# Spectral convolution: column transform with 65 streamed cosine and sine columns, transposes as 64-row tiles

## What was changed

The transform along h streams 65 columns (33 cosines and 32 sines of the frequencies 0 to 32) in place of 128 (a real and an imaginary column for each of 64 frequencies). The real and imaginary rows' products go to two overlapping places of the bank, so each quarter bank holds 63 columns of one kind, two shared columns and 63 of the other. VectorE forms the positive and negative frequencies by sums and differences as it builds the blocks. The spectrum's layout follows; its copy is three instructions in place of one. The transposes are two of 64 rows each in place of one of 128 rows, and ScalarE copies two banks with one instruction. VectorE's loop over the spectrum's rows is unrolled.

```diff
@@ -51,8 +51,9 @@
 ROOT_AT, SPECTRUM_AT = 7, (11, 12, 13, 15)

 
-T_FW, T_GH, T_EH, T_EW, T_ID, T_MASK = 0, 256, 768, 1280, 1536, 1664
-T_ALL = 1696
+WAVES = 2 * MODE + 1
+T_FW, T_GH, T_EH, T_EW, T_ID, T_MASK = 0, 256, 516, 1028, 1284, 1412
+T_ALL = 1444

 
 def constant_table():
@@ -65,8 +66,10 @@
     kh = np.concatenate([np.arange(MODE), np.arange(R - MODE, R)])
     q = np.arange(P)
     h = (2 * CHUNK * (q // CHUNK) + DUO * (q % DUOS) + q // DUOS % DUO)[:, None] + np.arange(2)[None, :] * CHUNK
-    b = 2 * np.pi * ((h[:, :, None] * kh) % R) / R
-    g = np.stack([np.stack([np.cos(b), -np.sin(b)], 2), np.stack([np.sin(b), np.cos(b)], 2)], 2)
+    b = 2 * np.pi * ((h[:, :, None] * np.arange(MODE + 1)) % R) / R
+    cos, sin = np.cos(b), np.sin(b)
+    g = np.stack([np.concatenate([cos[:, :, :MODE], -sin[:, :, 1:MODE], cos[:, :, MODE:], sin[:, :, MODE:]], 2),
+                  np.concatenate([-sin[:, :, MODE:], cos[:, :, MODE:], cos[:, :, :MODE], sin[:, :, 1:MODE]], 2)], 2)
     t[:, T_GH:T_EH] = g.reshape(P, -1)
     back = (BAND * np.arange(R // BAND)[None, :] + np.arange(BAND)[:, None]).reshape(-1)
     d = 2 * np.pi * ((kh[:, None] * back) % R) / R
@@ -111,7 +114,7 @@

         ring = sb("ring", [P, XSLOTS, CELL])
         work = sb("work", [P, 2, C * P])
-        spectrum = sb("spectrum", [P, KH, KP, N, 2])
+        spectrum = sb("spectrum", [P, KH, 2, KP, N])
         const = sb("const", [P, T_ALL])
         ones = sb("ones", [P, P])
         w_lin = sb("w_lin", [C, C])
@@ -362,10 +365,11 @@
                                psum[:, k % 2, :].rearrange("p (h c) -> p c h", c=C)).then_inc(rows_w_copied, 1)

             def copy_rows_h(n):
-                for f in range(FILLS):
-                    act.wait_ge(turned, FILLS * n + f + 1)
-                    nc.scalar.copy(rows_h[:, :, 4 * f:4 * f + 4],
-                                   psum[:, TURN_BANKS[f % 4], :].rearrange("p (c m) -> p m c", c=4)).then_inc(rows_h_copied, 1)
+                for i in range(FILLS // 2):
+                    act.wait_ge(turned, FILLS // 2 * n + i + 1)
+                    bank = TURN_BANKS[2 * (i % 2)]
+                    nc.scalar.copy(rows_h[:, :, 8 * i:8 * i + 8].rearrange("p (g m) c -> p g m c", g=2),
+                                   psum[:, bank:bank + 2, :].rearrange("p g (c m) -> p g m c", c=8)).then_inc(rows_h_copied, 1)

             def take_root(n):
                 act.wait_ge(var_ready, n + 1)
@@ -375,8 +379,11 @@

                 act.wait_ge(fh_done, 4 * n + b + 1)
                 act.wait_ge(chan_ready, n + 1)
-                nc.scalar.activation(spectrum[:, :, 4 * b:4 * b + 4, ds(n, 1), :].rearrange("p k q n r -> p q (n r) k"),
-                                     psum[:, 4 + b, :].rearrange("p (q r k) -> p q r k", q=4, r=2),
+                bank = psum[:, 4 + b, :].rearrange("p (q j) -> p j q", q=4)
+                for r in range(2):
+                    nc.scalar.activation(spectrum[:, 0:KH - 1, r, 4 * b:4 * b + 4, n], bank[:, (WAVES * r):(WAVES * r) + KH - 1, :],
+                                         ACT.Identity, scale=chan[:, 0:1])
+                nc.scalar.activation(spectrum[:, KH - 1, :, 4 * b:4 * b + 4, n], bank[:, KH - 1:KH + 1, :],
                                      ACT.Identity, scale=chan[:, 0:1]).then_inc(spectrum_copied, 1)

             for k in range(CHUNKS):
@@ -533,23 +540,34 @@
             find_scale_of_image(N - 1)

 
-            dve.wait_ge(turned, FILLS * N)
+            dve.wait_ge(turned, FILLS // 2 * N)
             nc.vector.memset(blocks.rearrange("p b q v k n r -> p (b q v k n r)"), 0.0).then_inc(blocks_cleared, 1)
             dve.wait_ge(spectrum_copied, 4 * N)
-            nc.vector.tensor_tensor(spectrum[0:C, 0, 0, :, 0], spectrum[0:C, 0, 0, :, 0], dc_all[0:C, :], ALU.add
+            nc.vector.tensor_tensor(spectrum[0:C, 0, 0, 0, :], spectrum[0:C, 0, 0, 0, :], dc_all[0:C, :], ALU.add
                                     ).then_inc(blocks_cleared, 1)
             dve.wait_ge(blocks_cleared, 2)
-            with dve.Fori(0, 8) as it:
+            def combine(rows, k, sign, out):
+
+                if k == 0 or k == MODE:
+                    even = spectrum[rows, k + k - (k > 0), :, :, :]
+                    nc.vector.tensor_scalar(out[:, :, 0, :, 0], even[:, 0], 1.0, None, ALU.mult)
+                    nc.vector.tensor_scalar(out[:, :, 0, :, 1], even[:, 1], 1.0, None, ALU.mult)
+                    nc.vector.tensor_scalar(out[:, :, 1, :, 0], even[:, 1], -1.0, None, ALU.mult)
+                    return nc.vector.tensor_scalar(out[:, :, 1, :, 1], even[:, 0], 1.0, None, ALU.mult)
+                even, odd = spectrum[rows, k, :, :, :], spectrum[rows, MODE - 1 + k, :, :, :]
+                add, sub = (ALU.add, ALU.subtract) if sign > 0 else (ALU.subtract, ALU.add)
+                nc.vector.tensor_tensor(out[:, :, 0, :, 0], even[:, 0], odd[:, 1], add)
+                nc.vector.tensor_tensor(out[:, :, 0, :, 1], even[:, 1], odd[:, 0], add)
+                nc.vector.scalar_tensor_tensor(out[:, :, 1, :, 0], even[:, 1], -1.0, odd[:, 0], ALU.mult, sub)
+                return nc.vector.tensor_tensor(out[:, :, 1, :, 1], even[:, 0], odd[:, 1], add)
+
+            for it in range(8):
                 for s in range(8):
                     dve.wait_ge(mix_done, 8 * it + s + 1)
-                    kh = 4 * it + s if s < 4 else 4 * it + MODE + s - 4
+                    k, sign = (4 * it + s, 1) if s < 4 else (MODE - 4 * it - (s - 4), -1)
                     for half in range(2):
                         rows = slice(C * half, C * (half + 1))
-                        z = spectrum[rows, kh, :, :, :]
-                        b = blocks[rows, s % 4, :, :, half, :, :]
-                        nc.vector.tensor_scalar(b[:, :, 0], z, 1.0, None, ALU.mult)
-                        nc.vector.tensor_scalar(b[:, :, 1, :, 0], z[:, :, :, 1], -1.0, None, ALU.mult)
-                        ins = nc.vector.tensor_scalar(b[:, :, 1, :, 1], z[:, :, :, 0], 1.0, None, ALU.mult)
+                        ins = combine(rows, k, sign, blocks[rows, s % 4, :, :, half, :, :])
                     ins.then_inc(blocks_ready, 1)

 
@@ -614,7 +632,7 @@
             def along_w(n, two, turned_out=False):

                 if turned_out:
-                    pe.wait_ge(rows_h_copied, FILLS * n - 2)
+                    pe.wait_ge(rows_h_copied, FILLS // 2 * n - 1)
                 if two:
                     pe.wait_ge(rows_w_copied, CHUNKS * n + 2 * two)
                 for g in range(2):
@@ -634,24 +652,29 @@
             def turn(n):

                 pe.wait_ge(rows_w_copied, CHUNKS * (n + 1))
-                for f in range(FILLS):
-                    if f >= 4:
-                        pe.wait_ge(rows_h_copied, FILLS * n + f - 3)
-                    for c in range(4):
-                        ins = nc.tensor.transpose(psum[:, TURN_BANKS[f % 4], c * P:(c + 1) * P], rows_w[:, 4 * f + c, :], ident)
+                for i in range(FILLS // 2):
+                    if i >= 2:
+                        pe.wait_ge(rows_h_copied, FILLS // 2 * n + i - 1)
+                    for c in range(8):
+                        for g in range(2):
+                            rows = slice(C * g, C * (g + 1))
+                            ins = nc.tensor.transpose(psum[:, TURN_BANKS[2 * (i % 2) + g], C * c:C * (c + 1)],
+                                                      rows_w[rows, 8 * i + c, :], ident[rows, rows])
                     ins.then_inc(turned, 1)

             def along_h(n, q):

                 if q == 0:
-                    pe.wait_ge(rows_h_copied, FILLS * (n + 1))
-                for half in range(2):
-                    for ri in range(2):
+                    pe.wait_ge(rows_h_copied, FILLS // 2 * (n + 1))
+                for ri in range(2):
+                    for half in range(2):
                         for odd in range(2):
                             m = half * 2 * KW + ri * KW + 2 * q + odd
-                            ins = nc.tensor.matmul(psum[odd * C:(odd + 1) * C, 4 + q // 4, (q % 4) * P:(q % 4 + 1) * P],
+                            at = (q % 4) * P + ri * (P - WAVES)
+                            ins = nc.tensor.matmul(psum[odd * C:(odd + 1) * C, 4 + q // 4, at:at + WAVES],
                                                    rows_h[:, m, :], gh[:, half, ri, :],
-                                                   start=(half, ri) == (0, 0), stop=(half, ri) == (1, 1))
+                                                   start=(half, ri) == (0, 0), stop=(half, ri) == (1, 1),
+                                                   skip_group_check=True)
                 if q % 4 == 3:
                     ins.then_inc(fh_done, 1)
                 if q in (1, 2):
```

## The computation

```python
def _L0_conv_ref(x, w0, w1, res_w, res_b):        # m = 32, r = 256
    res = jnp.einsum('nhwi,io->nhwo', x, res_w) + res_b
    xt = jnp.transpose(x, (0, 3, 1, 2))
    x_ft = jnp.fft.rfft2(xt, s=(r, r), norm='ortho')
    blk0 = x_ft[:, :, :m, :m]
    blk1 = x_ft[:, :, r - m:, :m]
    W0 = w0[..., 0] + 1j * w0[..., 1]
    W1 = w1[..., 0] + 1j * w1[..., 1]
    out0 = jnp.einsum('nixy,xyio->noxy', blk0, W0)
    out1 = jnp.einsum('nixy,xyio->noxy', blk1, W1)
    # out0 and out1 go into the same corners of an empty spectrum, out_ft
    y = jnp.fft.irfft2(out_ft, s=(r, r), norm='ortho')
    y = jnp.transpose(y, (0, 2, 3, 1))
    return jax.nn.silu(y + res)

x = x + _L0_conv_ref(_gn(x), w0, w1, res_w, res_b)   # _gn: group norm, 32 groups
```

## Where the time went without the edit

| what | value |
|---|---|
| median of 3 runs (lowest to highest) | 1513.0 us (1509.14 to 1513.45) |
| the profiled execution's own time | 1509.97 us |
| its span in the profile | 1508.2 us |
| busy share of the span: PE, PEld, DVE, ACT | 87%, 58%, 71%, 34% |
| DMA busy share, 120 to 340 us, in four windows | 0.94, 0.96, 0.96, 0.89 (then 0.96 from 340 to 380 us) |
| DMA busy share, 400 to 420 us, around a turn | 0.74 |
| last load of x issued; first products with the weights | 436.9 us; 484.5 us |
| TensorE's granted clock, 120 to 380 us; 520 to 700 us | 0.97 to 1.00; 0.50 |

### Its profile

How to read it: one execution, slowest core, us unless ns; L and a number is a source line. 1 busy time by engine, 2 the same in 40 slices (tenths; PEclk the granted TensorE clock), 3 DMA queues, 4 the chain that set the end, 5 groups by cost and what they waited for, 6 DMA issues and landing times.

```text
span 1508.2 us, 51788 instructions
## 1 busy us (share of the span) xinstructions
PE 1318.2 (87%) x23090; PEld 874.5 (58%) x23090; DVE 1066.7 (71%) x2219; ACT 512.6 (34%) x716; POOL 54.3 (4%) x58
## 2 busy tenths in 40 slices
PE   4899999999998555553699999999999999999997
PEld 1445545545547444443466676766666676666664
DVE  4788887987985422222078888888888878888886
ACT  1324423423424100000244444444444444444432
POOL 0000000000000000000400100101001010000000
PEclk9999999999999655555799999999999999999999
DMA  9999989989987999999759999999999999999996
GB/s 318 329 306 301 318 287 308 315 277 306 313 273 197 319 310 309 308 309 290 225 185 358 359 392 363 379 369 361 385 358 383 371 359 388 362 357 364 366 369 258
DMA packets 415363, 490.32 MB, mean 325 GB/s; under 512 B 11594, under 2 KB 281930, under 8 KB 415178
## 3 DMA queue, kind: packets, MB, share of 16 engines
q1 hardware_dynamic: 404010, 470.75, 94.4%
q0 software_dynamic: 2464, 8.40, 2.4%
q10 hardware_dynamic: 8704, 8.39, 1.7%
HBM read 344.89 MB, written 142.61 MB: 323 GB/s over the span
## 4 chain that ended last, share of the span: by engine, by line
PE 62%; DMA 11%; SPq 10%; DVE 8%; ACT 5%; issue 3%; POOL 0%; DVEq 0%; ACTq 0%; POOLq 0%
PE psum L718 17%; PE psum L730 15%; PE psum L741 10%; PE psum L705 9%; SPq L255 7%; PE psum L627 6%; DMA ring<-x 6%; DVE cells L466 6%; DMA ring<-w 4%; SPq L222 3%; ACT work L367 3%; PE psum L652 3%; PE psum L692 2%; ACT spectrum L378 1%; DVE early L466 1%
## 5 line engine op out<-in xcount | busy, mean ns | idle before, releaser
L576 DVE TENSOR_TENSOR ring<-psum,ring 128x512 f32<-128x512 f32 x512 | 329.3, 685 | 141.4 <-PE psum L741 135.6
L420 ACT ACTIVATE work<-psum 128x1024 f32<-128x1024 f32 x256 | 248.6, 1022 | 390.7 <-PE psum L730 390.5
L570 DVE STREAM_TRANSPOSE work<-ring 128x2048 f32<-128x2048 f32 x128 | 294.6, 2302 | 57.4 <-PE psum L718 42.6
L466 DVE BATCH_NORM_STATS2 cells<-ring 128x6 f32<-128x256 f32 x800 | 263.6, 410 | 66.7 <-DMA ring<-x 66.6
L627 PE MATMUL psum<-ring,const 64*64 64x512 f32 x2048 | 245.0, 618 | 37.1 <-ACT work L361 19.2
L718 PE MATMUL psum<-work,w_cur 32*64 32x512 f32 x4096 | 268.3, 603 | 1.4 <-issue 0.7
L730 PE MATMUL psum<-const,spectrum 64*128 64x256 f32 x2048 | 250.3, 384 | 0.0
L741 PEld LDWEIGHTS psum<-const,work 64*128 64x128 f32 x4096 | 158.2, 138 | 117.2 <-issue 103.0
L692 PE MATMUL psum<-ring,work 128*32 128x64 f32 x4096 | 115.8, 297 | 105.7 <-DMA ring<-w 82.1
L730 PEld LDWEIGHTS psum<-const,spectrum 64*128 64x128 f32 x2048 | 187.4, 189 | 20.8 <-issue 1.6
L741 PE MATMUL psum<-const,work 64*128 64x64 f32 x4096 | 175.6, 225 | 1.5 <-DVE ring L576 1.5
(11 more groups left out here) (54 smaller groups left out, 471.2 us busy)
## 6 DMA issues: line engine op xcount, KB each, us to landing
ring<-x SPq DMA_DIRECT2D x256, 512.0 KB, 8.5
ring<-x SPq DMA_DIRECT2D x128, 1024.0 KB, 9.9
out<-ring SPq DMA_DIRECT2D x128, 1024.0 KB, 7.2
ring<-w SPq DMA_DIRECT2D x128, 512.0 KB, 7.6
mixed_modes<-work ACTq DMA_DIRECT2D x32, 256.0 KB
work<-mixed_modes POOLq DMA_DIRECT2D x16, 512.0 KB, 9.9
const<-table SPq DMA_DIRECT2D x1, 848.0 KB, 4.7
spare<-table SPq DMA_DIRECT2D x4, 0.0 KB
```

The costliest lines, as they stand in the source:

```text
L420: nc.scalar.activation(tail_cell[u % 2][:, :, i:i + 3:2, :].rearrange("p m r q -> p r m q"), psum[:, 2 * i:2 * i + 2, :].rearrange("p r (m ...
L466: ins = nc.vector.bn_stats(target[:, g, :], rows[:, :, :, 2 * g:2 * g + 2])
L570: nc.vector.transpose(xt[u % 2], x_flat[u % USLOTS]).then_inc(xt_ready, 1)
L576: ins = nc.vector.tensor_tensor(row, psum[:, bank, :], row, ALU.add)
```

## Measured

Change in run time: -0.85%.

| | before | changed |
|---|---|---|
| median of 6 runs each (lowest to highest) | 1511.78 us (1508.6 to 1515.64) | 1499.39 us (1496.71 to 1503.84) |
| ratio of the times, 95% interval | | 0.9915 (0.9897 to 0.9933) |
| busy PE, PEld, DVE, ACT, us in the profile | 1318.2, 874.5, 1066.7, 512.6 | 1261.7, 815.7, 1108.2, 510.5 |

The kernel is 12 us faster. The table has two profiles of the changed kernel; the first is of its slowest run (1503.84 us). In the table a "scale" is VectorE's last instruction for an image's scale; the seventh comes after the eighth image's third macro.

The account below looks back on a forecast made before the run. The prediction took a once-an-image loop through VectorE's scale, ScalarE's copies, along_w, along_h, the turn and the refill to bound the first stage; 5.6 + 3 - 1, about 8 us saved, gave 1505 us, range 1493 to 1513.

Parts of the forecast that it names:

- The loop, and the slack beside it: First stage: a loop returning once an image, about 57 us, sets the pace; only two of eight along_h bursts lie on it.
- The burst, 1.9 to about 1.5 us: One along_h burst of 32 records: taken between 28 ns a record for streaming and a weight-load floor of 54 ns.
- Two bursts in seven images, 5.6 us: First-stage loop: two shortened along_h bursts in each of seven images were to save 5.6 us.
- Along_h after the last image, 3 us: The along_h run behind the last image, 11.53 us long, was to give about 3 us.
- Faster transposes bring nothing: The turn: ScalarE's copies pace it as much as TensorE, 0.97 us for two banks either way, so no gain.
- About 1 us lost once to the spectrum copies and the block building: Ahead of the first product: three spectrum copies for one and longer block building cost about 1 us once, later hidden.
- The slower outcome named, two-bank copies at 1.4 us: ScalarE's strided two-bank copies: seven on the loop cost 3 us more in each of eight images, about 1533 us.

## Afterwards

### Why the prediction held in its direction and range, and where its steps missed

The forecast was 1505 us, in a range of 1493 to 1513; the kernel took 1499.39 us (1511.78 before), and in a second measurement 1496.6 us beside the same 1511.78 (ratio 0.9895). The main cause of the gain is the shorter column transform. With it alone, the turn as before, the kernel gained 8 us (ratio 0.9947, 0.9928 to 0.9966), and with the turn too 12 us (0.9915). The main reason that it is no more is the loop through the scale: about 70 us of TensorE work were taken out of the first stage (along_h from 127.3 to about 75 us, the transposes from 61.9 to 44.0), and most of that was never on the path. Of what the loop itself became shorter, the clock took most back.

- **The loop, and the slack beside it: right.** The forecast said that the first stage is set by a loop from VectorE's scale through ScalarE, the last along_w, the turn, the refill and VectorE's next macro, with only two of an image's eight along_h bursts on it. When four of the other bursts were done twice, the kernel took 1502.82 us (ratio 0.9918, as without it), although TensorE got 28 us more to do. When ScalarE's spectrum copies were moved behind the copies that the last along_w needs, the period fell from 55.7 to 53.4 us and the ratio to 0.9812 (0.9788 to 0.9837). Part of that is the clock (below), which came back with the shorter wait.
- **The burst, 1.9 to about 1.5 us: this term was mis-sized.** It fell to 1.08 us (32 records, 34 ns each). The step that failed was the floor: the forecast read the loads' 54 ns a record (111.2 us by 2,048) as a cost of its own, untouched by the change, and put the burst near it. With 65 streamed columns the same loads of 64 columns were busy for 32 ns a record (65.0 us by 2,048). Their busy time had followed the matmuls that they run beside, so it was no floor. What sets the 34 ns, where the forecast had 28 for the streaming alone, no run shows. The Trainium skill, "TensorE: Matmul & The Clock Gate", section "LDWEIGHTS (loading the stationary operand)", has a load take its columns divided by 1.2 GHz, 53 ns for 64. The row of before agrees with it, the 32 ns after do not, as a rate; the measurement decides. The Trainium skill, "TensorEngine Tiling (Array Packing)", section "Key Properties", says that different tiles can load and multiply in parallel, and along_h's loads alternate between two column halves: the 32 ns agree with that.
- **Two bursts in seven images, 5.6 us: near by luck.** Between the first and the seventh scale the profiles show 2.9 us in one and 5.4 us in the other. At 0.82 us a burst it would have been 11.5 us. From the end of an image's last along_w to the next refill the loop became 1.9 us shorter (19.6 to 17.6 us): 1.4 us by the bursts, of which the one ahead of the turn left the path, and the rest by the turn, which the forecast had at nothing. Over six periods that is 11.6 us, and the slower clock took 8.6 and 8.3 us of it back.
- **Along_h after the last image, 3 us: near.** By the forecast's own 1.5 for 1.9 us it would have been 2.4. The long run went from 11.53 to 7.81 us, and the seventh scale to the first product from 37.5 to 33.2 and 33.4 us. It is on the path while it is long: with two passes added there the kernel took 17.5 us more (1514.11 against 1496.6 us, 12.9 us of them in this stretch of the traces), though with one pass added the time did not grow (ratio 0.9909, 0.9873 to 0.9944), which stays open. In one profile of the changed kernel the chain ahead of the first product runs through VectorE's scale and ScalarE's copies, in the other still through along_h, so a still shorter one would bring little.
- **"Faster transposes bring nothing", so the turn at nothing: wrong.** With the turn put back, transposes and copies together, the kernel lost some 5 us (ratio 0.9947 against 0.9915); the chains have half a microsecond of it in each image. ScalarE does pace the turn, as forecast: the transposes wait 14.5 us for its copies. But the copies became cheaper: two banks in one instruction take 59.5 us in all (64 copies, 0.93 us each), one bank at a time 63.7 us (128 copies, 1.00 us for two). The forecast took 0.97 us for both from two rows, and those rows were too coarse for it. The Trainium skill, "ScalarE: Activation LUTs", section "What ACT_TABLE_LOAD costs", gives an ACTIVATE with immediate scale and bias a fixed 186 ns, and lets neighbours overlap by about 93; by that page 64 instructions fewer are an estimated 6 us. The trace has 4.2 us.
- **About 1 us lost once to the spectrum copies and the block building: small, as forecast.** From the end of along_h to the first product it is 3.3 and 3.0 us, 3.1 before. From the first to the last product, where the forecast had the rest hidden, it is 221.5 and 223.2 us, against 220.4.
- **Not foreseen: the clock.** With less to do TensorE waits longer for the scale (31.6 us in all in place of 13.3, from 60 to 440 us), and its granted clock is lower behind the wait. From 440 to 460 us the mean was 1.00 (2.4 GHz throughout) before and 0.83 after (first profile), so a part of that stretch was at the lower level, 1.2 GHz; the along_w that stands there, behind a wait of 5.68 us for ScalarE, took 6.35 us in place of 3.66. The same along_w took 3.66 us in five of seven images before and 5.36 in two; in the changed kernel it took 5.0 to 6.4 us in all seven (5.1 to 6.7 in the second profile). It stands on the loop, and from the first to the seventh scale it became 8.6 and 8.3 us longer in sum. In the whole first stage along_w became dearer by 11 us (245.0 to 256.0 us busy).
- **The slower outcome named, two-bank copies at 1.4 us: did not come.** They last 1.03 us. (Its 3 us in each of eight images on 1513 us would have made 1537, and not 1533.)

What stays open: the sum of the trace's own differences is good to some 7 us only, because the last stage, which is the same in both kernels, took 797.1 to 803.9 us in three profiles. That the clock's loss is what the loop gave back is a sum from the traces; no run changed the clock by itself.

### What to carry to other kernels

Before a cheaper instruction is priced, find the loop that sets the stage and count how often the instruction stands on it: here most of 70 us fell into waits, while a few lines that moved a wait (ScalarE's spectrum copies set later in its order) gave about a further 1% (ratio 0.9812 against 0.9915 and 0.9895). Look too at what TensorE's clock does behind a wait that the change makes longer: here most of what the loop gained was lost there. A weight load's busy time that runs beside a matmul of the same length need not be a floor (54 ns a record became 32 here); look for a group where the columns are few. When two engines take turns on a stretch, make the slower one's instructions larger, as with the two-bank copies (59.5 us in place of 63.7).

### What the runs showed of the hardware that was not expected

- Float32 loads of 64 weight columns over 128 rows, alternating between two column halves, went at 32 ns a record (65.0 us by 2,048), at 54 ns when the matmuls beside them streamed 128 columns.
- Float32 transposes of 64 rows by 128 took 43 ns each (44.0 us by 1,024), so 86 ns for the pair that replaces one of 128 rows at 121 ns (61.9 us by 512).
- TensorE's granted clock fell where its waits had grown, although its work had become less. The windows from 440 to 460 us (length; busy us of PE, PEld, DVE, ACT, POOL with instructions; granted clock; DMA share; GB/s), before and changed; PE is busy 17.56 and 12.67 us, the clock 1.00 and 0.83. Behind them is the along_w of that stretch in the chain of before (start us, length us, what), 3.66 us, which took 6.35 us in the changed kernel:

```profile
440.00:460.00 20.00, 17.56 (x204) 11.25 (x196) 17.91 (x61) 10.27 (x17) 0.00 (x0) 1.00 1.02 272
```

```profile
440.00:460.00 20.00, 12.67 (x196) 7.22 (x192) 14.21 (x49) 11.05 (x22) 0.00 (x0) 0.83 1.00 257
```

```profile
450.32 3.66 PE psum L627 x32
```

- Giving TensorE work did not bring the clock back by itself: with four bursts done twice in each image the wait for ScalarE was 20.2 us in all, and the along_w behind it still took 5.2 to 6.6 us in six of seven images. With the spectrum copies moved later in ScalarE's order and that wait down to 3.5 us it took 3.66 us in all seven.
